# Dealing the large matmuls of k and V between the small matmul groups of a windowed attention

## The chip, the cores and the metric

The kernel runs on one core of one Trainium2 chip. The metric is the device time of one execution in microseconds; lower is better. Engines are named as in the profile: PE is TensorE (PEld is its weight loading), DVE is VectorE, ACT is ScalarE, POOL is GpSimd, SP is SyncE, which here only issues DMAs.

## The reference, cut to what matters

The input is `x` of 2 x 1024 tokens by 128 features. A layer norm and a small linear attention run first, then a layer norm and a six-layer block, and a last layer norm. The six layers take nearly all of the time. Each one is

```python
def attn_layer(x, Wqkv, qs, ksc, Wo):          # 16 heads of 64
    q, k, v = split(x @ Wqkv)
    q, k = l2norm(q) * qs, l2norm(k) * ksc
    q = q * cos * scale + rotate_half(q) * sin * scale
    k = k * cos / scale + rotate_half(k) * sin / scale
    # windows of 32 queries, each against its own window and the one before
    attn = softmax(where(mask, -max, (q @ k.T) * 8))
    return (attn @ v) @ Wo

for i in range(6):
    x = attn_layer(shift_tokens(x), ...) + x
    x = ffn_layer(shift_tokens(x), ...) + x     # layer norm, 128 -> 2 x 341, gelu gate, 341 -> 128
```

## The kernel before

The 2048 tokens are 16 tiles of 128, so six layers are `NT` = 96 tiles `g`. The tiles run through a software pipeline of slots `s`; each engine's program walks through the slots in an order written out by hand, and the engines meet only at semaphores. In slot `s` the heads 0 to 7 (h = 0) and 8 to 15 (h = 1) of tile `s` are projected, tile `s - 1` gets its transposes, its V and its scores, tile `s - 2` has its probabilities transposed, and tile `s - 3` gets the product with V and the output projection. The feed-forward layer of a chunk of four tiles is spread over the four slots k = 0 to 3 (`ffn_down`, `ln_variance`, `ln_spread`, `ln_centre`, `gate`, `value`).

PE's order in a slot is: `qk(s, 0)`, `transposes(s - 1, 0)`, `av(s - 3)`, `transposes(s - 1, 1)`, `qk(s, 1)`, `v(s - 1)`, `out_transposes(s - 3)`, `scores(s - 1)`, `prob_transposes(s - 2)`, `project(s - 3)`.

- `qk` and `v` are large matmuls: for each of two PSUM banks three products of 128 x 128 weights with 512 columns (high by high, high by low, low by high), six in all, through the helper `split_mm`. The trace shows six instructions for each call.
- `av` (the product with V) and `scores` are small matmuls: 64 calls each of a 64 x 32 stationary tile and 64 columns, in `PAIRS` = 8 groups of 8 calls. A call is two matmul instructions in the trace, so a group is 16. `scores` begins with two matmuls of the mask (128 x 128 weights, 512 columns) into the same two banks.
- PSUM has eight banks, `ps[:, 0]` to `ps[:, 7]`. Both halves of `qk` write banks 0 and 1. So `qk(s, 1)` waits for `prod_done[0]`: ACT squares the banks (`square`, line 433) and DVE then forms the two rotary products (`products`, lines 679 and 683).
- Both halves of `transposes` write banks 4 and 5, so the second waits for `t_evac[0]`, the two ACT copies `evac_t` (lines 449 and 450). `v` and `prob_transposes` use banks 4 and 5 too. `scores` uses 2 and 3, `av` and `out_transposes` 6 and 7.
- POOL adds the two rotary products (`add`, line 326), refines the inverse norms (`newton_step`, lines 331 to 337) and scales (`scale`, line 345); `transposes(s - 1, h)` waits for `scaled[h]`.
- ACT's order in a slot is `square(s, 0)`, `evac_t` twice, `square(s, 1)`, `exp_rest`, `evac_v(s - 1)`, `inverse_guess(s)` (lines 438 and 442), `evac_o`, `evac_p`, `exp_bank`. DVE's is `subtract(s - 2)`, `residual`, `sums`, `products(s, 0)`, a square sum, `outputs(s - 3)`, a square sum, `bounded(s)`, `products(s, 1)`, `minima(s - 1)`.
- SP copies V to HBM and reads it back in windows (`place`, line 234), once the previous `av` is done.
- `out_transposes(g)` reads `prob[:, g % 2]`, and `subtract(g + 2)` writes it again. Before the change PE's own order keeps them apart.

Of the kernel before, what the change touches and what calls it, by code (L numbers as in the profile page):

```python
# [11 lines left out]
P = 128  # L12
# [7 lines left out]
TPC = CH // P  # L20
# [3 lines left out]
HALF = INNER // 2  # L24
# [6 lines left out]
NT = DEPTH * TILES  # L31
# [17 lines left out]
def program(nc, x, Wq, bq, Wk, bk, Wv, bv, Wo, bo, Wqk6, Wv6, Wo6, qk_scale, ln_g, ln_b,  # L49
            W1, b1, W2, b2, c_mats, c_rot, c_mask, x1_keep, v_keep, out):  # L50
    ctx = ExitStack()
    with ctx:
# [18 lines left out]
        x_hl = sb("x_hl", [P, 2, 2, CH], F32R)  # L71

        wqk = sb("wqk", [P, 2, 2, 2, 2 * HALF], F32R)
        w_raw = sb("w_raw", [P, 2 * HALF])
        wv = sb("wv", [P, 2, 2, INNER], F32R)
# [35 lines left out]
        ps = ctx.enter_context(nc.psum_tensor("ps", [P, 8, CH], F32))  # L111
# [29 lines left out]
        def raw(l, i):  # L141
# [27 lines left out]
        v_done, v_evac, v_kept, av_done, on_done, ot_done, o_evac, y_done, xmid_done = map(  # L169
            sem, ["v_done", "v_evac", "v_kept", "av_done", "on_done", "ot_done", "o_evac", "y_done", "xmid_done"])  # L170
# [415 lines left out]
        def _(dve):  # L586
# [74 lines left out]
            for c in range(CHUNKS):  # L661
                b, col = chunk_cols(c)
# [42 lines left out]

            def subtract(g):
                dve.wait_ge(mn_done, g + 1)
                ve.tensor_tensor(prob[:, g % 2, 0:PAIRS, :], ps[:, 2, :].rearrange("p (a n) -> p a n", n=2 * WIN),
                                 mn[:, 0:PAIRS].unsqueeze(2).broadcast_to([P, PAIRS, 2 * WIN]),
                                 ALU.subtract).then_inc(sub_done, 1)  # L710
# [102 lines left out]
        def _(pe):  # L813
            te = nc.tensor

            def mm(o, lhsT, rhs, start=True, stop=True, **kw):
                return te.matmul(o, lhsT, rhs, start=start, stop=stop, **kw)  # L817
# [79 lines left out]
            ln4(1, lambda c: ysb[:, c], la_ysb)  # L897
            ln4(2, x1_chunk, la_x1)

            def split_mm(o, hl, lo, w, col):  # L900

                mm(o, hl[:, 0, lo:lo + P], w[:, 0, col:col + HALF], stop=False)
                mm(o, hl[:, 0, lo:lo + P], w[:, 1, col:col + HALF], start=False, stop=False)
                return mm(o, hl[:, 1, lo:lo + P], w[:, 0, col:col + HALF], start=False)

            def qk(g, h):
                l, c = g // TILES, g // TPC
                if g % TILES == 0:
                    pe.wait_ge(wlo_done, 3 * l + h + 1)
                if h == 0 and g % TPC == 0:  # L910
                    pe.wait_ge(xlo_done, c + 1)

                if h:
                    pe.wait_ge(prod_done[0], g + 1)
                elif g:
                    pe.wait_ge(prod_done[1], g)
                for a in range(2):
                    ins = split_mm(ps[:, a, :], x_hl[:, c % 2], (g % TPC) * P, wqk[:, l % 2, h], a * HALF)
                ins.then_inc(qk_done[h], 1)

            def transposes(g, h):
                if h:
                    pe.wait_ge(t_evac[0], g + 1)
                elif g >= 2:
                    pe.wait_ge(pt_evac, g - 1)
                pe.wait_ge(scaled[h], g + 1)
                for a in range(2):
                    for i in range(4):
                        ins = tr(ps[:, 4 + a, i * P:(i + 1) * P], rotA[:, g % 2, h, a * HALF + i * P:a * HALF + (i + 1) * P])
                ins.then_inc(t_done[h], 1)  # L930

            def scores(g):
                pe.wait_ge(t_evac[0], g + 1)
                pe.wait_ge(t_evac[1], g + 1)
                if g:
                    pe.wait_ge(sub_done, g)
                    pe.wait_ge(expB_done, g)
                first = g % TPB == 0
                for e in range(2):

                    mm(ps[:, 2 + e, :], ident_b[:], mask[:, 0 if first else 1, :].unsqueeze(1).broadcast_to([P, PAIRS, 2 * WIN]),
                       stop=False, skip_group_check=True)
                o = (g % 3) * P
                for a in range(PAIRS):
                    for w in range(NW):
                        for e in range(2):
                            def part(j0, n, col):
                                return mm(ps[WIN * w:WIN * w + WIN, 2 + e, a * 64 + j0:a * 64 + j0 + n],
                                          qT[64 * e:64 * e + 64, a, WIN * w:WIN * w + WIN],
                                          kT[64 * e:64 * e + 64, a, col:col + n],  # L950
                                          start=False, stop=True, skip_group_check=True)
                            if w or (o and not first):
                                ins = part(0, 2 * WIN, o + WIN * (w - 1))
                            else:
                                if not first:
                                    part(0, WIN, 3 * P - WIN)
                                ins = part(WIN, WIN, o)
                ins.then_inc(s_done, 1)

            def v(g):  # L960
                l, c = g // TILES, g // TPC
                if g % TILES == 0:
                    pe.wait_ge(wlo_done, 3 * l + 3)
                pe.wait_ge(t_evac[1], g + 1)
                for h in range(2):
                    ins = split_mm(ps[:, 4 + h, :], x_hl[:, c % 2], (g % TPC) * P, wv[:, l % 2], h * HALF)
                ins.then_inc(v_done, 1)

            def prob_transposes(g):
# [8 lines left out]
            def av(g):  # L978
                pe.wait_ge(pt_evac, g + 1)
                pe.wait_ge(placed, PLACED * (g + 1))  # L980
                for m in range(PAIRS):
                    for w in range(NW):
                        for r in range(2):
                            ins = mm(ps[WIN * w:WIN * w + WIN, 6 + r, m * HD:(m + 1) * HD],
                                     PT[64 * r:64 * r + 64, m, WIN * w:WIN * w + WIN],
                                     Vw[64 * r:64 * r + 64, w, m * HD:(m + 1) * HD], skip_group_check=True)
                ins.then_inc(av_done, 1)

            def out_transposes(g):
# [67 lines left out]
            def slot(s):  # L1057
                k, c = s % 4, s // 4
                late = 0 <= c - 2 < NC
                if k == 0 and 0 <= c - 3 < NC:  # L1060
                    ffn_down(c - 3, s)
                if k == 1 and late:
                    ln_variance(c - 2)
                if k == 2 and late:
                    gate(c - 2, 2, s)
                    gate(c - 2, 0, s)
                if k == 3 and late:
                    value(c - 2, 1, s)
                if s < NT:
                    qk(s, 0)  # L1070
                if k == 1 and late:
                    ln_spread(c - 2)
                if k == 3 and late:
                    value(c - 2, 0, s)
                if 0 <= s - 1 < NT:
                    if k == 2 and late:
                        pe.wait_ge(gelu_done, NB * (c - 2) + 2)
                    if k == 3 and late:
                        pe.wait_ge(hm_done, NB * (c - 2) + 1)
                    transposes(s - 1, 0)  # L1080
                if 0 <= s - 3 < NT:
                    if k == 0 and c >= 3:
                        pe.wait_ge(xout_done, c - 2)
                    if k == 1 and late:
                        pe.wait_ge(lnm_done, c - 1)
                    if k == 2 and late:
                        pe.wait_ge(gelu_done, NB * (c - 2) + NB)
                    if k == 3 and late:
                        pe.wait_ge(hm_done, NB * (c - 2) + NB)
                    if s > 3:  # L1090
                        pe.wait_ge(xmid_done, s - 3)
                    av(s - 3)
                if 0 <= s - 1 < NT:
                    transposes(s - 1, 1)
                if s < NT:
                    qk(s, 1)
                if 0 <= s - 1 < NT:
                    v(s - 1)
                if 0 <= s - 3 < NT:
                    out_transposes(s - 3)  # L1100
                if 0 <= s - 1 < NT:
                    scores(s - 1)
                if 0 <= s - 2 < NT:
                    prob_transposes(s - 2)
                if k == 0 and late:
                    ln_centre(c - 2, s)
                if 0 <= s - 3 < NT:
                    project(s - 3)
                if k == 1 and late:
                    gate(c - 2, 1, s)  # L1110
                if k == 2 and late:
                    value(c - 2, 2, s)
# [88 lines left out]
```

## Time and profile before

| | |
|---|---|
| median of 3 runs | 1925.47 us (1920.12 to 1925.59) |
| the profiled execution | 1929.67 us, its span 1927.9 us |
| granted TensorE clock, mean | 0.95 of full speed |
| instructions | 74238 |
| PE busy | 1682.0 us, 87% of the span |
| DVE busy | 1325.8 us, 69% |
| ACT busy | 1137.1 us, 59% |
| POOL busy | 1057.6 us, 55% |

Busy time counts matmuls whose ends are modelled and which overlap, so a busy PE is not PE at its peak. What an instruction group really takes is read from the start of one group to the start of the next.

### The profile page before, as it was taken

What the parts mean: (1) busy time and instruction counts of PE and PEld (TensorE: products, weight loads), DVE (VectorE), ACT (ScalarE), POOL (GpSimd) and SP (SyncE); (2) the same over time, 40 slices, a digit from 0 to 9 for tenths busy, and PEclk for the clock granted to TensorE, in tenths of its full rate; (3) what the DMA queues carried; (4) which work ended last, traced back from release to release, by engine and by line L of the source; (5) the groups of instructions that cost most, each with busy time, mean ns of one, the idle gap of its engine ahead of it and who ended that gap; (6) DMA issues with size and microseconds to landing.
All of it is one profiled execution on the core that took longest, in us unless ns stands there. A gap on an engine that the chain in (4) does not pass through costs nothing.

```text
span 1927.9 us, 74238 instructions
## 1 busy us (share of the span) xinstructions
PE 1682.0 (87%) x33124; PEld 1327.2 (69%) x33124; DVE 1325.8 (69%) x1586; ACT 1137.1 (59%) x2212; POOL 1057.6 (55%) x899
## 2 busy tenths in 40 slices
PE   7668998989888899999998899889999989998976
PEld 5357777767677777677777677767777677776763
DVE  3547877767666777777777677767877767766732
ACT  3236675666565665666664665655765665664632
POOL 2346665665555656566665556555666656555500
PEclk8769999999999999999999999999999999999988
DMA  3004444344343443454343443434453433442330
GB/s 108 28 18 111 111 117 108 91 101 109 81 118 95 109 94 91 110 129 106 87 106 84 106 119 98 104 78 107 111 129 87 106 91 84 107 95 77 101 78 22
DMA packets 95437, 183.65 MB, mean 95 GB/s; under 512 B 10024, under 2 KB 29440, under 8 KB 95104
## 3 DMA queue, kind: packets, MB, share of 16 engines
q1 hardware_dynamic: 95120, 178.91, 36.7%
q8 instruction: 262, 4.29, 0.9%
q14 instruction: 55, 0.45, 0.1%
HBM read 126.45 MB, written 52.56 MB: 93 GB/s over the span
## 4 chain that ended last, share of the span: by engine, by line
PE 55%; issue 16%; DVE 11%; ACT 10%; POOL 8%; DMA 0%; POOLq 0%; DVEq 0%; SPq 0%; ACTq 0%
PE ps L817 42%; PE ps L820 13%; ACT sq L433 4%; DVE rotB L683 4%; DVE ssum L715 2%; POOL rotA L345 2%; POOL rotA L326 2%; DVE nrm L689 2%; ACT prob L460 1%; ACT gl L513 1%; POOL wqk L309 1%; DVE gl L752 1%; ACT L508 1%; ACT L515 1%; POOL ln_r L350 1%
## 5 line engine op out<-in xcount | busy, mean ns | idle before, releaser
L326 POOL TENSOR_TENSOR rotA<-rotA,rotB 128x1024 f32<-128x1024 f32 x192 | 457.0, 2380 | 389.0 <-DVE rotB L683 389.0
L345 POOL TENSOR_TENSOR rotA<-rotA,rinv 128x1024 f32<-128x1024 f32 x192 | 365.5, 1904 | 9.8
L817 PE MATMUL ps<-wqk,x_hl 128*128 128x512 f32 x1152 | 342.0, 432 | 23.4 <-DVE rotB L683 21.5
L433 ACT ACTIVATE sq<-ps 128x1024 f32<-128x1024 f32 x192 | 197.2, 1027 | 218.5 <-PE ps L817 218.2
L679 DVE TENSOR_TENSOR rotA<-ps,rot_tab 128x1024 f32<-128x1024 f32 x192 | 234.7, 1222 | 118.8 <-ACT sq L433 118.5
L689 DVE TENSOR_REDUCE nrm<-sq 128x16 f32<-128x1024 f32 x192 | 233.2, 1215 | 81.6 <-ACT sq L433 81.6
L817 PEld LDWEIGHTS ps<-wqk,x_hl 128*128 128x128 f32 x1152 | 210.4, 191 | 103.0 <-issue 40.8
L449 ACT ACTIVATE qT<-ps 128x512 f32<-128x512 f32 x192 | 114.8, 598 | 209.6 <-PE ps L820 209.6
L820 PE MATMUL ps<-mats,rotA 128*128 128x128 f32 x1552 | 212.0, 280 | 27.2 <-ACT kT L450 16.9
L683 DVE TENSOR_TENSOR rotB<-ps,rot_tab 128x1024 f32<-128x1024 f32 x192 | 233.3, 1215 | 0.0
L820 PE MATMUL ps<-mats,prob 128*128 128x128 f32 x1536 | 215.2, 285 | 15.6 <-issue 12.9
L817 PEld LDWEIGHTS ps<-oT,wo 128*128 128x128 f32 x1536 | 203.0, 211 | 32.1 <-issue 30.8
L817 PE MATMUL ps<-oT,wo 128*128 128x128 f32 x1536 | 209.3, 294 | 16.5 <-issue 15.4
L820 PEld LDWEIGHTS ps<-mats,rotA 128*128 128x128 f32 x1552 | 176.6, 143 | 59.0 <-ACT kT L450 22.1
L480 ACT ACTIVATE PT<-ps 128x1024 f32<-128x1024 f32 x96 | 98.4, 1025 | 198.5 <-PE ps L820 198.5
L817 PE MATMUL ps<-kT,qT 64*32 64x64 f32 (+1 forms) x13184 | 157.5, 221 | 62.2 <-issue 62.2
L820 PEld LDWEIGHTS ps<-mats,prob 128*128 128x128 f32 x1536 | 180.0, 145 | 43.7 <-issue 19.9
L817 PEld LDWEIGHTS ps<-kT,qT 64*32 64x32 f32 x13184 | 137.1, 105 | 102.1 <-issue 102.1
L460 ACT ACTIVATE prob<-ps,mn 128x64 f32<-128x64 f32 x768 | 168.0, 341 | 2.9 <-DVE mn L703 2.6
L817 PE MATMUL ps<-Vw,PT 64*32 64x64 f32 x12288 | 147.4, 229 | 23.0 <-DVE gl L752 10.4
L331 POOL TENSOR_TENSOR newt<-rinv 128x32 f32<-128x32 f32 x96 | 23.1, 240 | 253.4 <-ACT rinv L442 253.4
L817 PEld LDWEIGHTS ps<-Vw,PT 64*32 64x32 f32 x12288 | 129.7, 107 | 44.6 <-issue 20.0
(124 smaller groups left out, 2434.6 us busy)
## 6 DMA issues: line engine op xcount, KB each, us to landing
Vw<-v_keep SPq DMA_DIRECT2D x192, 512.0 KB, 6.7
v_keep<-Vs SPq DMA_DIRECT2D x96, 512.0 KB, 4.7
rot_tab<-in_c_rot SPq DMA_DIRECT2D x48, 128.0 KB, 6.3
w_raw<-in_c_wqk SPq DMA_DIRECT2D x11, 512.0 KB, 4.6
wo<-in_c_wo SPq DMA_DIRECT2D x6, 512.0 KB, 7.8
w_raw<-in_c_wv SPq DMA_DIRECT2D x5, 512.0 KB, 4.2
w<-in_c_w SPq DMA_DIRECT2D x6, 342.0 KB
kT<-in_L_attn_x SPq DMA_DIRECT2D x4, 256.0 KB, 4.6
```

The lines of the kernel that those rows point to most:

```text
L326: gp.tensor_tensor(rotA[:, g % 2, h, :], rotA[:, g % 2, h, :], rotB[:, h, :], ALU.add).then_inc(add_done[h], 1)
L345: gp.tensor_tensor(qk, qk, rinv[:, h, :].unsqueeze(2).broadcast_to([P, HEADS, HD]), ALU.mult).then_inc(scaled[h], 1)
L433: ac.activation(sq[:], ps[:, 0:2, :].rearrange("p a n -> p (a n)"), ACT.Square).then_inc(sq_done[h], 1)
L449: ac.activation(qT[:, 4 * h:4 * h + 4, :], ps[:, 4, :].rearrange("p (a n) -> p a n", a=4), ACT.Copy)
L460: ins = ac.activation(prob[:, g % 2, i, :], ps[:, 3, a * 64:a * 64 + 64], ACT.Exp, bias=mn[:, i:i + 1], scale=-1.0)
L480: ac.activation(PT[:].rearrange("p a n -> p (a n)"), ps[:, 4:6, :].rearrange("p a n -> p (a n)"), ACT.Copy).then_inc(pt_evac, 1)
L679: ve.tensor_tensor(rotA[:, g % 2, h, :].rearrange("p (a h d) -> p a h d", a=2, d=HD), qk, tab[:, 0, :].rearrange("p (a d) -> p a d", a=2). ...
L683: ve.tensor_tensor(rotB[:, h, :].rearrange("p (a h d) -> p a h d", a=2, d=HD), swapped, tab[:, 1, :].rearrange("p (a d) -> p a d", a=2).un ...
L689: ve.tensor_reduce(nrm[:, h, :], sq[:].rearrange("p (a d) -> p a d", d=HD), AX.X, ALU.add).then_inc(nrm_done[h], 1)
L715: ve.tensor_reduce(ssum[:], prob[:, g % 2], AX.X, ALU.add).then_inc(sum_done, 1)
L817: return te.matmul(o, lhsT, rhs, start=start, stop=stop, **kw)
L820: return te.matmul(o, i, ident, start=True, stop=True, is_transpose=True)
```

## The change

PE's order in a slot becomes: `qk(s, 0)`, `transposes(s - 1, 0)`, `transposes(s - 1, 1)`, then `av(s - 3)` and `qk(s, 1)` dealt into each other, then `scores(s - 1)` and `v(s - 1)` dealt into each other, `out_transposes(s - 3)`, `prob_transposes(s - 2)`, `project(s - 3)`. A new helper `beside` takes in turn one part of each: one group of 8 small calls, one large matmul, one group, one large matmul, and so on. There are 8 groups and 6 large matmuls, so the last two groups follow each other. The number of matmuls and their operands are the same. `v` now ends at the end of `scores` and `qk(s, 1)` at the end of `av`. As `scores` now comes ahead of `out_transposes`, DVE's `subtract(g)` gets a wait for `ot_done`.

```diff
             def subtract(g):
                 dve.wait_ge(mn_done, g + 1)
+                if g >= 2:
+                    dve.wait_ge(ot_done, g - 1)
...
-            def split_mm(o, hl, lo, w, col):
-
-                mm(o, hl[:, 0, lo:lo + P], w[:, 0, col:col + HALF], stop=False)
-                mm(o, hl[:, 0, lo:lo + P], w[:, 1, col:col + HALF], start=False, stop=False)
-                return mm(o, hl[:, 1, lo:lo + P], w[:, 0, col:col + HALF], start=False)
+            def split_part(o, hl, lo, w, col, i):
+
+                return mm(o, hl[:, i // 2, lo:lo + P], w[:, i % 2, col:col + HALF], start=(i == 0), stop=(i == 2))
...
             def qk(g, h):
...
-                for a in range(2):
-                    ins = split_mm(ps[:, a, :], x_hl[:, c % 2], (g % TPC) * P, wqk[:, l % 2, h], a * HALF)
+                hl, lo, w = x_hl[:, c % 2], (g % TPC) * P, wqk[:, l % 2, h]
+                for i in range(6):
+                    ins = split_part(ps[:, i // 3, :], hl, lo, w, i // 3 * HALF, i % 3)
+                    yield
                 ins.then_inc(qk_done[h], 1)
...
+            def beside(*parts):
+
+                parts = list(parts)
+                while parts:
+                    for part in list(parts):
+                        if next(part, True):
+                            parts.remove(part)
...
             def scores(g):          # and av(g): a yield after each of the 8 groups
...
+                    yield
                 ins.then_inc(s_done, 1)
...
             def v(g):
...
-                for h in range(2):
-                    ins = split_mm(ps[:, 4 + h, :], x_hl[:, c % 2], (g % TPC) * P, wv[:, l % 2], h * HALF)
+                hl, lo, w = x_hl[:, c % 2], (g % TPC) * P, wv[:, l % 2]
+                for i in range(6):
+                    ins = split_part(ps[:, 4 + i // 3, :], hl, lo, w, i // 3 * HALF, i % 3)
+                    yield
                 ins.then_inc(v_done, 1)
...
                 if s < NT:
-                    qk(s, 0)
+                    beside(qk(s, 0))
...
                     transposes(s - 1, 0)
+                    transposes(s - 1, 1)
...
-                    av(s - 3)
+                beside(*([av(s - 3)] if 0 <= s - 3 < NT else []), *([qk(s, 1)] if s < NT else []))
                 if 0 <= s - 1 < NT:
-                    transposes(s - 1, 1)
-                if s < NT:
-                    qk(s, 1)
-                if 0 <= s - 1 < NT:
-                    v(s - 1)
+                    beside(scores(s - 1), v(s - 1))
                 if 0 <= s - 3 < NT:
                     out_transposes(s - 3)
-                if 0 <= s - 1 < NT:
-                    scores(s - 1)
                 if 0 <= s - 2 < NT:
                     prob_transposes(s - 2)
```

## Rows read from the trace of the kernel before

**Rows 1.** Stretches of the span: busy us and count of each engine, clock, DMA.

```profile
100.00:150.00 50.00, 30.16 (x241) 23.83 (x240) 25.32 (x28) 16.37 (x31) 24.80 (x20) 0.70 0.13 32
800.00:1200.00 400.00, 362.00 (x7517) 288.36 (x7516) 293.50 (x353) 253.41 (x501) 239.17 (x203) 0.98 0.42 105
```

**Rows 2.** The chain that ended last, by engine.

```profile
PE 55%; issue 16%; DVE 11%; ACT 10%; POOL 8%; DMA 0%; POOLq 0%; DVEq 0%; SPq 0%; ACTq 0%
```

**Rows 3.** Timeline of one slot: start us, us, engine line operation, count, idle before.

```profile
1035.14 1.03 PE L820 MATMUL ps<-mats,rotA 128*128 128x128 f32 x8
1036.10 1.48 PE L817 MATMUL ps<-Vw,PT 64*32 64x64 f32 x128
1036.73 0.60 ACT L450 ACTIVATE kT<-ps 128x512 f32<-128x512 f32 x1
...
1037.51 1.09 PE L820 MATMUL ps<-mats,rotA 128*128 128x128 f32 x8
1037.53 1.22 DVE L683 TENSOR_TENSOR rotB<-ps,rot_tab 128x1024 f32<-128x1024 f32 x1
...
1038.80 1.65 PE L817 MATMUL ps<-wqk,x_hl 128*128 128x512 f32 x6 [0.19 <-DVE rotB L683]
...
1040.29 1.53 PE L817 MATMUL ps<-wv,x_hl 128*128 128x512 f32 x6
...
1041.66 1.04 PE L820 MATMUL ps<-mats,prob 128*128 128x128 f32 x8
```

**Rows 4.** PE alone around the scores of an earlier slot, the same columns.

```profile
1006.40 0.59 PE L817 MATMUL ps<-mask,ident_b 128*128 128x512 bf16 x2
1006.92 1.48 PE L817 MATMUL ps<-kT,qT 64*32 64x64 f32 x128
1008.33 1.09 PE L820 MATMUL ps<-mats,prob 128*128 128x128 f32 x8
1009.26 1.95 PE L817 MATMUL ps<-oT,wo 128*128 128x128 f32 x16
```

**Rows 5.** PE from 1006.92 to 1007.17 us: the second mask matmul, the first small ones.

```profile
1006.61 0.38 PE L817 MATMUL ps<-mask,ident_b 128*128 128x512 bf16 x1
1006.92 0.45 PE L817 MATMUL ps<-kT,qT 64*32 64x64 f32 x32
```

**Rows 6.** PE's last small matmuls up to 1008.34 us, and its first transpose behind them.

```profile
1007.94 0.46 PE L817 MATMUL ps<-kT,qT 64*32 64x64 f32 x24
1008.33 0.33 PE L820 MATMUL ps<-mats,prob 128*128 128x128 f32 x1
```

**Rows 7.** The longest kind of gap inside a small group, from PE's timeline at 968 us.

```profile
969.37 1.38 PE L817 MATMUL ps<-kT,qT 64*32 64x64 f32 x117
973.33 0.33 PE L817 MATMUL ps<-kT,qT 64*32 64x64 f32 x11 [2.58 <-issue]
```

**Rows 8.** PE's groups by form: busy us, mean ns, idle before and its releasers.

```profile
L817 PE MATMUL ps<-kT,qT 64*32 64x64 f32 x11008 | 156.3, 226 | 52.0 <-issue 52.0
...
L817 PE MATMUL ps<-Vw,PT 64*32 64x64 f32 x12288 | 147.4, 229 | 23.0 <-DVE gl L752 10.4 <-issue 8.7 <-DVE xn L747 1.0
...
L817 PE MATMUL ps<-kT,qT 64*32 64x32 f32 x2176 | 64.9, 198 | 10.2 <-issue 10.2
```

**Rows 9.** POOL and ACT in the slot of group 3.

```profile
1041.93 1.02 ACT L474 ACTIVATE Vs<-ps 128x1024 f32<-128x1024 f32 x1
...
1043.03 0.23 ACT L438 ACTIVATE lnn<-nsq 128x32 f32<-128x32 f32 x1
...
1043.60 0.24 POOL L331 TENSOR_TENSOR newt<-rinv 128x32 f32<-128x32 f32 x1 [2.37 <-ACT rinv L442]
...
1044.89 1.90 POOL L345 TENSOR_TENSOR rotA<-rotA,rinv 128x1024 f32<-128x1024 f32 x1
...
1046.76 2.35 POOL L326 TENSOR_TENSOR rotA<-rotA,rotB 128x1024 f32<-128x1024 f32 x1
```

**Rows 10.** A POOL group of the weights' low parts, over the whole span.

```profile
L309 POOL TENSOR_TENSOR wqk<-w_raw,wqk 128x1024 fp32r<-128x1024 f32 x11 | 26.0, 2361 | 0.0
```

More of the change, by code:

```diff
@@ L986, in av @@
                                      Vw[64 * r:64 * r + 64, w, m * HD:(m + 1) * HD], skip_group_check=True)
+                    yield
                 ins.then_inc(av_done, 1)
```

## The prediction

> **What bounds the kernel now.** I read the page's busy shares first, then the stretches, then the chain, and then PE's own timeline. In the middle of the span PE is busy for 362 of 400 us at a granted clock of 0.98, and no other engine passes 294 us [rows 1]. The chain that ended last lies on PE for 55% and on "issue" for 16%; no other engine has more than 11% [rows 2]. So the slots are bound by PE: what adds to PE's own order adds to the time, unless it takes the place of a wait. The view that decides is the timeline, read from the start of one group to the start of the next, because the durations shown overlap.
>
> There the reader sees four things. First, `av` sits in a shadow. `qk(s, 1)` starts at 1038.80, when DVE's second rotary product (1037.53 + 1.22 = 1038.75) is done, and until then PE has done the first transposes, `av` and the second transposes [rows 3]. Second, 128 small matmuls take 1.41 us from their first start to the start of the next group (1006.92 to 1008.33) [rows 4]. Third, they aren't evenly spaced: 32 of them have started 0.25 us after the first, 0.0078 us each [rows 5], while all 128 take about 1.26 us up to the last start (1.41 less the 0.15 below), 0.0099 us each. Fourth, going from a full 128 x 128 matmul to a small one and back has a price of its own, worked out next.
>
> **The price of going between the two kinds.** Way in: the second mask matmul starts 1006.61 and has 512 columns; the first small one starts 1006.92, 0.31 us later [rows 5]. Between full matmuls of 512 columns the distance is 0.21 (mask to mask, 1006.40 to 1006.61 [rows 4, 5]) to 0.25 (six of `qk` in 1038.80 to 1040.29 [rows 3]); I take 0.22. So the way in costs 0.09. Way out: the last of the small starts lies about 0.15 us ahead of the first transpose at 1008.33 (the row's 24 shown as 0.46 end at 1008.40, and a small one lasts 0.22, so the last starts near 1008.18 [rows 6]). A small one's own share at this point would be about 0.05 (0.0078 for one of eight that run together), which leaves about 0.09. Then the first full matmul behind the small ones is longer by 0.05: 1.09 for the eight transposes here against 1.04 for eight behind full matmuls [rows 3, 4]. Together 0.09 + 0.09 + 0.05 = 0.23 us for one trip in and out.
>
> The Trainium skill, "TensorEngine Tiling (Array Packing)", section "Key Properties", says that changing the tiling mode, as against the tile, drains the engine. By that rule each of the dealt positions pays, and the sum is the one below; if the rule held only between some modes, the term of the trips would shrink towards nothing. The trace agrees, as the 0.09 us stand there where no semaphore is waited for.
>
> **The change part by part.**
>
> *Trips.* Before, a slot has two trips: into and out of `av`, into and out of `scores`. After, `av` and `scores` are each cut into seven stretches (six single groups and one of two), so there are 14 trips: 12 more.
>
> *av and qk(s, 1).* The first group runs in the shadow. From the moment of `prod_done[0]`: six large matmuls of 0.22 + 0.05, five groups between them of 0.09 in + 16 x 0.0078 = 0.12 + 0.09 out, then 0.09 in, the last 32 small ones 0.25, and 0.09 out: 1.62 + 1.50 + 0.43 = 3.55 us. Before, 1.49 stood here (1038.80 to 1040.29 [rows 3]). This is +2.06. It has two causes: six trips more, and `av`, which was free in the shadow, now stands on the path.
>
> *scores and v.* From the first small start: six times (0.12 + 0.09 + 0.27 + 0.09) = 3.42, then 0.25 + 0.09: 3.76 us. Before: `v` 1.37 (1040.29 to 1041.66 [rows 3]) + `scores` 1.41 [rows 4] = 2.78. This is +0.98. What such an order can give back, small matmuls that start at 0.0078 instead of 0.0099 because their instructions stand ready, is in these figures: 128 x 0.0021 = 0.27 us in each of the two.
>
> Over 96 tiles: 96 x (2.06 + 0.98) = +292 us.
>
> *Second transposes right behind the first.* They wait for the copies of the first. In group 3 these end at 1036.73 + 0.60 = 1037.33, so the transposes would start near 1037.4 instead of 1037.51, end 0.9 later, and the first group of `av` would be through by 1038.6, still ahead of the 1038.75 of `prod_done[0]` [rows 3]. Cost nothing; DVE's products are the cover. With that cover gone it would be the idle time between 1036.0 and 1037.4, at most 1.3 us in a slot.
>
> *Gaps inside the small groups.* PE waits inside them for "issue", up to 2.58 us at once in the row [rows 7]: 52.0 + 10.2 us in `scores`, 8.7 in `av`, 70.9 us in all [rows 8]. No semaphore is waited for. They come where 256 instructions pass in 1.3 us; dealt, the same ones take 3.6. Bounds: all of the 70.9 comes back, or nothing. I take three quarters, -53 us, because a stall that is only late instructions shrinks by the 2.3 us that the group is longer, and most of the gap in the row is shorter than that.
>
> *DVE's new wait.* `subtract` waits for `mn_done`, 1.2 us of reduction behind the scores, and now for eight transposes behind the same scores (0.15 + 0.87). Both come together; nothing. Behind it stand `residual`, `sums` and `products`, which need `project` and a new `qk` anyway. The wait of ACT's `exp_bank` for the same semaphore is old.
>
> *ACT and POOL.* `inverse_guess` stands behind `evac_v` on ACT. Before, it began 2.74 us after `qk(s, 1)` ended (1043.03 less 1040.29) [rows 3, 9]. After, `v` ends with the deal: 0.34 (last small ones) + 0.52 (masks, 1006.40 to 1006.92 [rows 4]) + 3.4 = 4.3 us after `qk(s, 1)`, the copy takes 1.02 more [rows 9], so it begins near 5.4, late by 2.7. POOL's Newton steps (1.29, 1043.60 to 1044.89), scale (1.87), add (2.35) and scale (1.90) [rows 9] end at 5.4 + 0.57 + 7.41 = 13.4 us after `qk(s, 1)`. PE comes to the second transposes at 0.34 + 0.52 + 3.76 + 0.93 + 0.87 + 1.79 (project, 1009.26 on, by the row's 1.95 less its overlap) + 1.79 + 0.96 (qk and first transposes) + 1.2 (copies) = 12.2, and with some 2.6 of feed-forward matmuls at 14.8. So 1.4 us are spare. A weights' low part of 2.36 [rows 10] in 3 slots of 16 eats that: 18 x 0.9 = +16 us. SP's `place` waits for `av` later, but its loads have a whole slot.
>
> Sum: 292 - 53 + 16 = +255 us on the profiled 1929.7 us: 2185. The profiled run stands 4.2 us over the median of 1925.5, so against the median it is 2180 us, 13% slower.
>
> **The rivals.**
>
> *A. The trips cost nothing beside large matmuls (faster).* The large ones and the small ones would then overlap: what was seen at the masks and the transposes would be particular to these. A large matmul costs 0.22, and the two deals become 6 x 0.22 + 5 x 0.12 + 0.25 = 2.17 (+0.68) and 2.29 + 0.15 (-0.34): +0.34 us in a slot, +33 us, and with all stalls gone (-71) the time is 1888 us. The point from which it decides is a trip under 0.03 us (38 us over 96 x 12). Against it: 0.09 was seen both ways. The Trainium skill, "TensorE: Matmul & The Clock Gate", section "The mechanism", has weight loads pulled ahead of matmuls in flight where row groups don't conflict or the background buffer is free; by that the deal would hide loads, at the time of this rival. The trace speaks against it at the change of kind, where load and matmul start together.
>
> *B. Trips at half price.* With 0.12 a trip the sum loses 12 x 0.11 x 96 = 127 us: about 2050 us.
>
> *C. ACT and POOL become the bound.* If `evac_v` holds the guess back by 1 us more than worked out, PE waits some 0.5 us in each slot: +48, about 2228 us. For it: POOL's chain has only 1.4 us to spare.
>
> *D. The clock.* Where PE was busy for 30 of 50 us, the granted clock was 0.70, against 0.98 where it was busy for 90% [rows 1]. If the deals ran at 1.2 GHz, their 12 x 0.22 = 2.6 us of large and some 1.5 us of small matmuls in a slot would double: +4.1 us in a slot, +390 us, about 2570 us. Against it: PE has no longer pauses than before.
>
> **How the numbers follow.** The forecast holds 0.70, A 0.07, B 0.08, C 0.10, D 0.05. Low end of the unknown costs: no exposed load (12 x 0.05 x 96 = -58), all stalls back (-18), no POOL wait (-16): 2088. High end: small ones at 0.0099 throughout (+52) and no stall back (+53): 2285. The range is 2050 to 2270: the forecast but for its top, C, and the edge of B. About 0.3% is what a measurement tells from no change. Faster: 0.06 of A. Same: 0.02, the rest of A and the bottom of B. Slower: 0.92.
>
> **What the changed profile would show.** In a slot between `prod_done[0]` and the masks 3.6 us, behind the masks 3.8 us up to the transposes; each small group of 16 starts 0.31 us behind the large matmul's start; each large one some 0.15 us behind the last small one; gaps by "issue" in the small groups well under 71 us; a clock of 0.97 or so in the middle; ACT's line 438 later in the slot. The prediction is wrong if the large matmul streams while small ones start (A), if a trip measures near 0.1 (B), or if PE waits long for line 345 (C).

## The result, and the profile after

The changed kernel takes 2468.59 us (median of 5 runs, 2453.59 to 2470.74) against 1920.92 us for the kernel before on the same chip. The ratio is 1.2818, 95% interval 1.2777 to 1.2859: 548 us slower, where +255 us was forecast. The direction was right, the size was not, and the time lies outside the range. Among the experiments below, one execution each of e7, e9 and e12 stands apart from the others of its kernel (2159, 3249 and 3084 us); the medians given for them include it, and the ratios, which go by the fast executions alone, do not.

The profile after: the chain, PE's two kinds of large matmuls and the waits of the second transposes, then the small ones. Columns as in groups 2 and 8.

```profile
span 2451.8 us, 74332 instructions
...
PE 2143.2 (87%) x33124; PEld 1383.3 (56%) x33124; DVE 1331.8 (54%) x1586; ACT 1138.8 (46%) x2212; POOL 1053.0 (43%) x899
...
PE 64%; ACT 11%; POOL 9%; issue 9%; DVE 5%; DMA 0%; POOLq 0%; DVEq 0%; ACTq 0%; SPq 0%
...
L819 PE MATMUL ps<-wqk,x_hl 128*128 128x512 f32 x1152 | 499.4, 504 | 15.8 <-DVE rotB L683 13.0
...
L822 PE MATMUL ps<-mats,rotA 128*128 128x128 f32 x1552 | 229.2, 296 | 158.9 <-ACT kT L450 137.1
...
L819 PE MATMUL ps<-wv,x_hl 128*128 128x512 f32 x576 | 316.6, 550 | 0.0
...
L819 PE MATMUL ps<-kT,qT 64*32 64x64 f32 (+1 forms) x13184 | 264.8, 235 | 3.3 <-issue 3.3
L819 PE MATMUL ps<-Vw,PT 64*32 64x64 f32 x12288 | 256.0, 243 | 1.8 <-DVE xn L749 1.0
```

DVE, ACT and POOL do the same work in the same time; only PE's busy time has grown, by 461 us, with the same 33124 matmul instructions. The gaps by "issue" inside the small groups, 70.9 us in [rows 8], are 3.3. And 137.1 us are a wait of the transposes for ACT's copies that took 16.9 us before. PE's waits of this kind, before and then after (us in total, times, longest):

```profile
PE ps L820 <- ACT kT L450: 16.9, 17, 1.4
...
PE ps L822 <- ACT kT L450: 137.1, 89, 2.7
```

PE's timeline at the start of a dealt stretch answers to [rows 3]:

```profile
1224.89 1.03 PE L822 MATMUL ps<-mats,rotA 128*128 128x128 f32 x8
...
1227.14 1.09 PE L822 MATMUL ps<-mats,rotA 128*128 128x128 f32 x8 [1.22 <-ACT kT L450]
...
1228.16 0.34 PE L819 MATMUL ps<-Vw,PT 64*32 64x64 f32 x16
...
1228.64 0.47 PE L819 MATMUL ps<-wqk,x_hl 128*128 128x512 f32 x1
...
1229.05 0.34 PE L819 MATMUL ps<-Vw,PT 64*32 64x64 f32 x16
...
1229.32 0.49 PE L819 MATMUL ps<-wqk,x_hl 128*128 128x512 f32 x1
...
1229.74 0.34 PE L819 MATMUL ps<-Vw,PT 64*32 64x64 f32 x16
```

Read the starts. A group of 16 takes 0.27 us to the large matmul behind it (1229.05 to 1229.32), and the large one takes 0.42 to 0.43 to the next small one (1229.32 to 1229.74). The cycle is 0.70 us, where 0.57 was forecast. Among their own kind the 16 small ones would take 0.12 and the large one 0.22, so neither runs in the other's time.

A slot of another kind, PE alone, with ACT's gelu ahead of its copies:

```profile
1270.21 1.03 PE L822 MATMUL ps<-mats,rotA 128*128 128x128 f32 x8
1273.90 1.47 PE L822 MATMUL ps<-mats,rotA 128*128 128x128 f32 x8 [2.65 <-ACT kT L450]
...
1275.69 0.79 PE L819 MATMUL ps<-wqk,x_hl 128*128 128x512 f32 x1
1276.42 0.47 PE L819 MATMUL ps<-Vw,PT 64*32 64x64 f32 x16
1276.81 0.79 PE L819 MATMUL ps<-wqk,x_hl 128*128 128x512 f32 x1
```

The pause is 2.65 us, and behind it the cycle is 1.12 us. On ACT, a gelu ends at 1270.53; a load of its function table (1.28 us) and the square (1.02) follow, and the second copy ends at 1273.85. The stretches before, in and after these deals, with the granted clock as the eighth number (behind the five busy times):

```profile
1249.00:1273.00 24.00, 20.83 (x342) 13.52 (x339) 12.97 (x16) 15.45 (x28) 12.85 (x11) 1.00 0.29 72
1273.90:1290.90 17.00, 17.00 (x278) 8.22 (x278) 7.29 (x8) 3.11 (x5) 2.36 (x1) 0.52 0.30 65
1291.00:1320.00 29.00, 27.29 (x369) 18.99 (x369) 17.91 (x23) 14.15 (x33) 15.00 (x16) 0.93 0.26 74
```

The clock went to 1.2 GHz after the pause and stayed there through the 17 us of both deals, 20.5 us in all by its own record. In the kernel before, a fall behind a pause of 2.45 us was over after 3.4 us, with the projection's full matmuls running:

```profile
504.60 0.30 PE L817 MATMUL ps<-kT,qT 64*32 64x64 f32 x3 [2.45 <-issue]
...
506.10:509.50 3.40, 3.40 (x16) 3.10 (x15) 1.11 (x4) 3.40 (x10) 2.24 (x2) 0.50 0.02 5
509.60:530.00 20.40, 19.92 (x349) 15.08 (x348) 17.08 (x22) 10.18 (x21) 9.51 (x8) 1.00 0.37 97
```

From the clock's records of the two traces, between the starts of slots 4 and 95: before, 24 falls of 3.4 us each, 82 us; after, 33 falls, 379 us, of which 17 falls of 10 us or more hold 321. A time at the slow clock isn't a time lost: what runs there takes about twice as long.

The starts in both traces, slots 8 to 93, give this account of a slot in us (mean, and median where it differs):

| stretch of PE's order | before | after |
|---|---|---|
| first `qk` to second `qk` | 6.38 | 6.82 |
| second `qk` to the masks (before: `qk`, `v`, `out_transposes`) | 3.78 | 4.82 (4.33) |
| masks to the next transposes | 2.82 (1.94) | 5.81 (5.14) |
| the rest (after: with `out_transposes`, 0.87) | 5.20 | 6.26 |
| slot | 18.18 | 23.71 |

### The profile page after: what moved, and what is told of

The parts are those of the page before. It is cut to its first block, busy times and chain, and to the rows that moved or that the text cites. A ratio compares the mean times of both kernels' runs of the same rounds, so it can differ in the third digit from the quotient of the medians.

```text
span 2451.8 us, 74332 instructions
## 1 busy us (share of the span) xinstructions
PE 2143.2 (87%) x33124; PEld 1383.3 (56%) x33124; DVE 1331.8 (54%) x1586; ACT 1138.8 (46%) x2212; POOL 1053.0 (43%) x899
## 4 chain that ended last, share of the span: by engine, by line
PE 64%; ACT 11%; POOL 9%; issue 9%; DVE 5%; DMA 0%; POOLq 0%; DVEq 0%; ACTq 0%; SPq 0%
PE ps L819 54%; PE ps L822 10%; POOL rotA L345 3%; POOL rotA L326 3%; ACT oT L487 2%; DVE rotB L683 2%; ACT gl L513 1%; ACT prob L460 1%; ACT kT L450 1%; ACT sq L433 1%; DVE ssum L717 1%; DVE rotA L679 1%; ACT L508 1%; POOL wqk L309 1%; POOL ln_r L350 1%
## 5 line engine op out<-in xcount | busy, mean ns | idle before, releaser
L819 PE MATMUL ps<-wqk,x_hl 128*128 128x512 f32 x1152 | 499.4, 504 | 15.8 <-DVE rotB L683 13.0
L822 PE MATMUL ps<-mats,rotA 128*128 128x128 f32 x1552 | 229.2, 296 | 158.9 <-ACT kT L450 137.1
L725 DVE TENSOR_TENSOR prob<-ps,rsum 128x1024 f32<-128x1024 f32 x96 | 117.5, 1224 | 408.6 <-PE ps L819 408.6
L819 PE MATMUL ps<-wv,x_hl 128*128 128x512 f32 x576 | 316.6, 550 | 0.0
L822 PEld LDWEIGHTS ps<-mats,rotA 128*128 128x128 f32 x1552 | 192.0, 152 | 203.4 <-ACT kT L450 166.4
L819 PEld LDWEIGHTS ps<-wqk,x_hl 128*128 128x128 f32 x1152 | 227.7, 200 | 131.1 <-issue 57.0
L474 ACT ACTIVATE Vs<-ps 128x1024 f32<-128x1024 f32 x96 | 98.3, 1024 | 400.3 <-PE ps L819 400.3
L819 PE MATMUL ps<-kT,qT 64*32 64x64 f32 (+1 forms) x13184 | 264.8, 235 | 3.3 <-issue 3.3
L819 PE MATMUL ps<-Vw,PT 64*32 64x64 f32 x12288 | 256.0, 243 | 1.8 <-DVE xn L749 1.0
L819 PEld LDWEIGHTS ps<-oT,wo 128*128 128x128 f32 x1536 | 186.5, 196 | 45.6 <-ACT oT L487 27.9
```

The source lines that it names most:

```text
L474: ac.activation(Vs[:], ps[:, 4:6, :].rearrange("p a n -> p (a n)"), ACT.Copy).then_inc(v_evac, 1)
L725: ve.tensor_tensor(prob[:, g % 2].rearrange("p (r m) d -> p r m d", r=2), ps[:, 6:8, :].rearrange("p r (m d) -> p r m d", d=HD), rsum[:].r ...
L822: return te.matmul(o, i, ident, start=True, stop=True, is_transpose=True)
```

## The experiments

All times are medians beside runs of the kernel before on the same chip; "slow" is the time at 1.2 GHz, counted as above (82 us before, 379 after); "gaps" are all of PE's waits for issue (102 us before, 12 after). For all but e11 and e12 the diff is against the changed kernel. `in_turn` runs its parts one behind the other.

**e1: the order alone, nothing dealt.**

```diff
-                beside(*([av(s - 3)] ...), *([qk(s, 1)] ...))
+                in_turn(*([av(s - 3)] ...), *([qk(s, 1)] ...))
...
-                    beside(scores(s - 1), v(s - 1))
+                    in_turn(scores(s - 1), v(s - 1))
```

> The order of the changed kernel, but nothing dealt: av, then qk(s, 1), then scores, then v, each whole. Theory T (the trips between small and large matmuls cost the time, 0.36 us each at full clock, 12 more in a slot): only av leaves the shadow, about 0.9 us in a slot, so 1921 + 90 = 2010 us (1960 to 2060), granted clock again about 0.95. Theory O (the order costs it: second transposes that wait for ACT's copies, the inverse guess behind a late copy of V, PE's pauses and the clock that falls with them): at least half of the 548 us stay, 2200 us or more.

Measured 2273.62 us, ratio 1.1809 (1.1764 to 1.1853); slow 236, gaps 173. That is within what theory O expected. Theory T fails as the whole story: 347 us come without a trip more. From the first to the second `qk` it is 8.30 us instead of 6.38, gaps grow, and the transposes behind V's copy are late.

**e2 and e3: one deal each** (`in_turn` in the second place, or in the first).

> The changed kernel with only av and qk(s, 1) dealt; scores, then v, each whole. T: six trips fewer, 0.36 x 6 x 96 = 207 us and their share of the slow clock: about 2220 us (2170 to 2270), and gaps by issue in scores come back. O: within 80 us of the changed kernel's 2469.

> The changed kernel with only scores and v dealt; av, then qk(s, 1), each whole. T: the same six trips fewer, about 2220 us (2170 to 2270). O: the late copy of V (v ends with the deal) is still there, so this one stays near 2469, and e2, where v also ends late, too; e1 the same.

Measured 2359.56 us, 1.2278 (1.2214 to 1.2343), and 2278.87 us, 1.1836 (1.1773 to 1.1899). Neither expectation holds: e3 lies 9 us above T's range, and e2 between T's and O's. e3 equals e1 (5 us apart): its six trips are paid for, in the main, by fewer gaps (90 instead of 173), less slow clock (147 instead of 236) and no wait of the transposes for V's copy (0.7 instead of 18.6). e2 has the long falls: 18 of 10 us or more, 208 us of 273; e3 has one. So the long falls go with the deal right behind the pause.

**e4: the same deals in turns of two large matmuls.**

```diff
+            def take(part, n):
+                return part is not None and all(not next(part, True) for _ in range(n))
...
+                dealt(av(s - 3) ..., qk(s, 1) ..., ((3, 2), (3, 2), (2, 2)))
...
+                    dealt(scores(s - 1), v(s - 1), ((3, 2), (3, 2), (2, 2)))
```

> The changed kernel with the same two deals, in turns of three, three and two small groups and two large matmuls each: 6 stretches of small matmuls in a slot instead of 14. T: 8 trips fewer, 0.36 x 8 x 96 = 276 us, and some of the slow clock: about 2160 us (2110 to 2220). The timeline will show where the 0.43 us of a lone large matmul lie: in the start of the first of the pair (then first to second 0.33 or more and second to small 0.31) or at its end. O: near 2469, as the order and the ends of v and qk(s, 1) are the same.

Measured 2246.93 us, 1.1673 (1.1621 to 1.1725); slow 171, gaps 50, one long fall. This is 27 us above T's range, and far from O's. PE's timeline:

```profile
1203.59 0.72 PE L819 MATMUL ps<-kT,qT 64*32 64x64 f32 x48
1204.24 0.73 PE L819 MATMUL ps<-wv,x_hl 128*128 128x512 f32 x2
1204.90 0.46 PE L819 MATMUL ps<-kT,qT 64*32 64x64 f32 x32
```

A pair takes 0.66 us (1204.24 to 1204.90). The starts within it are 0.34 and 0.32 apart, against 0.23 between large matmuls among themselves. So of a lone one's 0.43 some 0.11 stand at its start and 0.10 at its end. With eight trips fewer, the two dealt stretches fall from medians of 4.33 + 5.14 to 2.94 + 4.13 us: 2.40 us, 0.30 for each trip. A longer run of small matmuls also goes back to the slower rate: the 48 above take 0.65 us, 0.50 without the way out, 0.0106 each. Without this a trip comes to about 0.35.

**e5, e6, e7: the two steps of the order taken apart.** e5 and e7 keep `av` between the transposes; e5 deals `scores` and `v`, e7 has them whole, `scores` first. e6 is the order before but for the pair of transposes:

```diff
                     transposes(s - 1, 0)
+                    transposes(s - 1, 1)
...
+                in_turn(av(s - 3)); in_turn(qk(s, 1)); in_turn(v(s - 1)); out_transposes(s - 3); in_turn(scores(s - 1))
```

> The order of before up to qk(s, 1) (first transposes, av, second transposes, qk(s, 1), all whole), then scores and v dealt, then out_transposes. Theory P (two prices: a trip costs 0.35 us; and the second transposes right behind the first leave PE idle for 1.3 to 2.9 us in a slot, after which the clock falls and stays at 1.2 GHz while it deals): no such pause here, so the clock stays near 0.95; 6 trips more, 0.35 x 6 = 2.1 us, less 0.3 for evenly fed small ones and 0.7 for gaps by issue, plus 0.5 for the late copy of V: +1.6 us in a slot, about 2080 us (2040 to 2110). Rival Q (dealing by itself lets the clock fall): clock 0.92 or less and 2130 us or more.

> The order of before but for one step: the second transposes stand right behind the first and av behind them; qk(s, 1), v, out_transposes, scores and the rest as before, nothing dealt. P: the pause comes in every slot and av leaves the shadow; e1 had 1.9 us more from the first qk to the second, so about 2105 us (2060 to 2150), clock 0.93. Rival R (the pause lies in the shadow of DVE's products, and only av's 1.41 us less what was spare count, 0.9 us): about 2010 us, clock 0.95.

> As e5, with scores and then v each whole: the other step of the new order, without a trip more. P: v ends 1.9 us later, its copy no longer lies under the scores, and the transposes of the probabilities and the projection behind it wait 0.5 to 0.9 us; about 1985 us (1950 to 2020), and e5 less e7 is the price of the six trips less the gaps by issue, 70 to 150 us. Rival: the late copy costs nothing, within 15 us of 1921.

Measured: e5 2124.89 us, 1.1036 (1.0995 to 1.1077), clock 0.946, slow 123, no long fall, gaps 63. It misses P's range by 15 us; rival Q is out, as dealing `scores` and `v` without the pause makes no long fall. e6 2218.0 us, 1.1546 (1.1512 to 1.158), clock 0.916, slow 273, gaps 228. e7 2138.47 us, 1.1098 (1.1044 to 1.1152), slow 208, gaps 150. e6 and e7 lie 68 and 118 us above P's ranges: both steps of the order cost more than expected. In e6 the pause is seen in a slot like that of [rows 3]:

```profile
1011.07 1.04 PE L822 MATMUL ps<-mats,rotA 128*128 128x128 f32 x8
...
1013.32 1.09 PE L822 MATMUL ps<-mats,rotA 128*128 128x128 f32 x8 [1.22 <-ACT kT L450]
...
1013.47 1.22 DVE L683 TENSOR_TENSOR rotB<-ps,rot_tab 128x1024 f32<-128x1024 f32 x1
...
1014.35 1.17 PEld L819 LDWEIGHTS ps<-Vw,PT 64*32 64x32 f32 x110 [0.17 <-issue]
...
1017.46 0.41 PE L819 MATMUL ps<-Vw,PT 64*32 64x64 f32 x18 [1.78 <-issue]
```

The pause itself lies under DVE's product (until 1014.69), but `av`, whole, now comes behind it, and here with a gap of its own. In e7 the late copy of V shows behind `out_transposes`:

```profile
1054.90 1.09 PE L822 MATMUL ps<-mats,prob 128*128 128x128 f32 x8 [0.24 <-ACT Vs L474]
...
1056.19 2.05 PE L819 MATMUL ps<-oT,wo 128*128 128x128 f32 x16 [0.20 <-ACT oT L487]
```

From the masks to the transposes e5 has a median of 5.14 and e7 of 3.45 us: 1.69 for six trips, less what the small ones gain; e5 is yet 14 us faster in all, since e7 has 87 us more of gaps and 85 us more at the slow clock.

**e8: scores in two halves.** Order of before, four groups of scores behind `qk(s, 1)`, then `v`, `out_transposes`, the other four.

> The order of before, with the scores cut in two halves: four groups right behind qk(s, 1), then v and out_transposes, then the other four. One trip more (0.35 x 96 = 34 us), no pause, v's copy still under small matmuls; the gaps by issue in scores (0.74 us in a slot of before, 71 us) should shrink by half or more, as 128 small ones no longer come at once. P: 1915 us (1890 to 1940), the only version of dealing that could pay. Rival (the gaps don't depend on how dense the small ones stand): 1950 to 1960 us.

Measured 2006.43 us, 1.0445 (1.0428 to 1.0461); gaps 115, slow 130. This is above both ranges. The gaps in `scores` grew from 62.2 to 85.1 us: halving a run of small matmuls at the same pace doesn't remove them, while the fine deals of the changed kernel have 3.3. Of the 85 us more, the trip is 34; beside it stand 48 us more at the slow clock, 13 more of gaps and 13 more of a wait of `ln_spread` for POOL (line 350, 38.8 us where it was 25.7).

**e9: the pause covered in part.**

```diff
                     transposes(s - 1, 0)
-                    transposes(s - 1, 1)
...
+                rest = av(s - 3) if 0 <= s - 3 < NT else None
+                take(rest, 4)
+                if 0 <= s - 1 < NT:
+                    transposes(s - 1, 1)
+                beside(*([rest] if rest else []), *([qk(s, 1)] if s < NT else []))
```

> The changed kernel, but four of av's eight groups stand whole between the first and the second transposes, and only the other four are dealt with qk(s, 1) (the last two large matmuls follow each other). 12 stretches of small matmuls instead of 14; the order behind is the changed kernel's. Theory P (prices of trips, and the uncovered pause whose fall of the clock lasts through the dealt stretches): from prod_done to the masks 4 x 0.70 + 2 x 0.24 = 3.3 us instead of 4.3, -96 us; the pause is covered for 0.7 us, the clock has hardly any fall of 10 us or more (17 of them, 321 us, in the changed kernel) and about 0.37 of 230 us at the slow clock come back, -85: about 2290 us (2240 to 2330). Rival (the clock falls because of the dealing itself): falls of 10 us or more stay, 2370 us.

Measured 2228.46 us, 1.1566 (1.1508 to 1.1623), 240 us under the changed kernel and 12 us below P's range; slow 109, no long fall. From the second `qk` to the masks 2.99 us instead of 4.82, and 5.44 instead of 5.81 behind the masks with the same dealing there. The part taken from the dealt stretch gives 1.41 us of this (medians 4.33 to 2.92), 135 us. PE's timeline shows what is left of the pause in a slot without gelu:

```profile
1198.24 0.86 PE L819 MATMUL ps<-Vw,PT 64*32 64x64 f32 x64
1199.53 1.09 PE L822 MATMUL ps<-mats,rotA 128*128 128x128 f32 x8 [0.43 <-ACT kT L450]
```

Over the whole span PE waits for these copies:

```profile
PE ps L822 <- ACT kT L450: 50.8, 56, 1.9
```

So the pause is shorter, 50.8 us in all instead of 137.1 and at most 1.9 instead of 2.7, and not gone. And e9 changes two things at once, as the dealt stretch behind it is shorter too.

**e10: the large matmuls in bf16.**

```diff
+            def bf16_part(o, i):
+                return mm(o, ident_b[:], ident_b[:].unsqueeze(1).broadcast_to([P, 4, P]), start=(i == 0), stop=(i == 2))
```

> The changed kernel with the large matmuls of k, that is of the second half of q and k, and of V replaced by as many of the same shape whose both operands are the bf16 identity, so these projections are left out; order, dealing and small matmuls are the same. It tells what of a trip is the weight load of the large matmul. By the mask's rows (second mask matmul 0.226 us behind the first where small ones stand ahead, against 0.216 otherwise) a bf16 load is all but hidden; in e4 the fp32r one shows 0.34 against 0.23. Expected: a lone large matmul takes 0.31 to 0.33 us instead of 0.43, the cycle 0.59 instead of 0.70, 12 x 0.11 x 96 = 127 us less: about 2330 us (2260 to 2360). Rival (the drain is all of it): cycle 0.70, 2469 us.

This kernel leaves out the projections of the second halves of q and k and of V. Measured 2253.15 us, 1.1697 (1.1639 to 1.1755), 7 us below the expected range; slow 164, two long falls.

```profile
1213.75 0.34 PE L819 MATMUL ps<-Vw,PT 64*32 64x64 f32 x16
1214.03 0.39 PE L819 MATMUL ps<-ident_b 128*128 128x512 bf16 x1
1214.34 0.34 PE L819 MATMUL ps<-Vw,PT 64*32 64x64 f32 x16
```

The lone large matmul takes 0.31 to 0.32 us instead of 0.43, the cycle 0.59. So 0.11 us of a trip go with the fp32r operands. Both operands were changed, but between full matmuls the type makes little difference (mask to mask 0.216 us, 0.23 in `qk` and `v`), and the weight load's own rows show 0.19 us for fp32r and 0.10 for bf16: it is the load, in the main. The time fell by 215 us, more than the 127 of the loads; with them went 215 us at the slow clock, which the expectation didn't count.

**e11 and e12: where the gaps by issue come from**, both against the kernel before.

```diff
-                                   [[INNER, 2 * WIN], [WIN * INNER, NW], [1, HALF]])
-                    sp.dma_start(Vw[64 * r:64 * r + 64], rows).then_inc(placed, 16)
+                                   [[INNER, 2 * WIN], [WIN * INNER, NW], [1, HD]])
+                    sp.dma_start(Vw[64 * r:64 * r + 64, :, 0:HD], rows).then_inc(placed, 16)
```

> The kernel of before, with the window reads of V cut to the first 64 of 512 columns of each half (an eighth of the bytes; the other columns of the windows are left as they stand, so their product with V is left out). It asks where the gaps by issue come from (102 us in the trace of before). Theory M (late instructions, because their fetch shares the DMA engines with V's transfers): the gaps fall to under 50 us, about 1870 us (1850 to 1895). Rival N (a matter of the instruction stream alone): gaps and time as before, 1921 us within 10.

This kernel leaves out most of the product with V. Measured 1832.14 us, 0.9515 (0.9481 to 0.9548), 18 us below M's range. The gaps are 25 us instead of 102, in scores 11.0 instead of 62.2:

```profile
L817 PE MATMUL ps<-kT,qT 64*32 64x64 f32 x11008 | 152.3, 226 | 10.9 <-issue 10.8
```

```diff
                 sp.wait_ge(v_evac, g + 1)
+                sp.wait_ge(s_done, g + 1)
                 sp.dma_start(v_keep[(t + 1) * P:(t + 2) * P], Vs[:]).then_inc(v_kept, 16)
```

> The kernel of before with one wait more on SP: V of a tile is written out only when the tile's scores are done (by s_done), some 1.5 us later, so that this transfer doesn't run beside the small matmuls of the scores. Nothing waits for it before the next slot. Theory M, which e11 bore out (gaps by issue shrink with V's traffic): part of the 62 us in scores comes back, 1895 us (1880 to 1912). Rival: the reads of V's windows, which start when av is done and last 6.7 us, are what delays the instructions: within 8 us of 1922.

Measured 1917.15 us, 0.9951 (0.9926 to 0.9975), gaps 92. It is faster than the kernel before by half a per cent. It lies in the rival's range (within 8 us of 1922) and outside M's, and the gaps in `scores` are 59.8 us instead of 62.2: when V is written hardly matters. e11 cut the reads alone, so the reads carry the effect of e11.

## Why the prediction was wrong, point by point

- **The price of a trip** failed, as a size: 0.23 us forecast, 0.35 to 0.36 measured (cycle 0.70, less 0.12 for the group and 0.22 for the large matmul). Two terms of it were too small. The last small matmul was given 0.05 us as its own share; its neighbours start 0.008 apart, so of the 0.15 up to the next full matmul 0.14 are the way out. And the exposed weight load was read from a transpose (0.05) where the fp32r matmul of 512 columns shows 0.11 (e4, e10). At full clock the two deals cost 4.33 - 1.49 = +2.84 and 5.14 - 1.94 - 1.37 = +1.83 us in a slot instead of +2.06 and +0.98: 156 us more over 96 slots.
- **"Second transposes: cost nothing"** failed. The argument from one slot holds for the path: where k is 0 or 3 the second `qk` starts as early as before (5.50 against 5.46, 6.42 against 6.45 us after the first), and the pause of 1.22 us lies within the 1.3 that the prediction named as idle time. But the slot read was one where ACT has no gelu. Where k is 2 the pause is 2.65 us and the second `qk` comes later (7.12 against 6.63 us; e9 has 6.83); where k is 1 the `ln_spread` waits on POOL and the pause comes on top. PE stands still 137.1 us for these copies in all. On the path they cost little; what they cost through the clock is the next point.
- **Rival D, the clock**, had a chance of 0.05 because "PE has no longer pauses than before". It has more of them and a longer one where k is 2, and there the dealt stretches mostly run at 1.2 GHz to their end (the second `qk` starts at the slow clock in 17 of the 21 such slots from 8 to 93). That is 0.49 + 0.67 = 1.16 us in a slot (means less medians in the account), 111 us. Both the pause and the fine deal behind it are needed. Without the pause e5 has no such fall, and with a shorter pause and a shorter deal e9 has none. With the pause as it was, e4 and e10, whose deals are coarser or quicker, have one and two, and e3, with `av` and `qk` whole behind it, has one, against 17. The single numbers of D were wrong; as a mechanism it is the second largest part of the miss.
- **The gaps by issue** came back nearly whole, 67.6 of 70.9 us where 53 was taken. The reason given, late instructions, is not shown: e11 shows that the gaps go with V's traffic, and e8 that halving a run of small matmuls doesn't shrink them.
- **ACT and POOL behind V's copy**: forecast 16 us. Measured in the account: +0.43 before the second `qk` (nearly all in the slots k = 1 and 2) and +0.19 in the rest, 60 us. In the slots k = 1 it is the wait of `ln_spread` for POOL (line 350), 43.7 us in all where it was 25.7; e9 (43.5) and e7 (44.9) have it too, so the pause doesn't make it. The 0.19 is a wait that the prediction left out: ACT's `evac_o` stands behind the late copy of V, and `project` waits for it (line 487), 23.7 us where it was 1.1. In e6, with `scores` in its old place, this one is 1.1 again.
- **Rivals A and B** fall with the timeline: no overlap, and a trip dearer than assumed. **Rival C**, a wait for POOL's line 345 in each slot, doesn't show: PE waits 20.4 us for it in all, 7.9 before.

The sum of a slot: 2.84 + 1.83 + 1.16 - 0.88 (gaps, mean less median before) + 0.43 + 0.19 = 5.57 us, against 5.53 counted; over 96 slots 535 of the 548 us.

What stays open: why the gaps grow when only the order changes (102 to 228 us in e6). V's transfers shift with the order, and e11 shows that they matter, but no run here ties a gap to a transfer. How much of the gain of e9 is the shorter pause and how much the shorter deal isn't separated. And e5 and e7 show that the costs of the order and of the deals don't add: the deals hide gaps which the order brings.

## What to carry to other kernels

Before small tiled matmuls are dealt between full ones, read two distances from the trace, small to full and full to small, and multiply their excess by the number of changes: here 0.35 us a trip, while better feeding could give 0.27 us in a whole group of 128. A step that looks covered in one slot must be read in each kind of slot, here also in the one where ACT runs the gelu first. And a pause that costs little on the path can still cost through the clock of what runs behind it.

## What the runs showed of the hardware

- A change between 64 x 32 tiles and the full array costs time both ways without any semaphore: 0.14 us out of the small ones, 0.10 into them, 0.11 more where the full matmul's weights are fp32r and 0.01 where they are bf16. The Trainium skill, "TensorEngine Tiling (Array Packing)", section "Key Properties", has such a change drain the engine. The traces of e4 and e10 agree, as each change has its price. The Trainium skill, "TensorE: Matmul & The Clock Gate", section "Weight-path perf modes", has a faster weight load for full 128-column weights that aren't fp32; by that rule most of the 0.11 would go with bf16, and e10 agrees (0.43 to 0.32).
- After pauses of 2.45 and 2.65 us the granted clock went to 1.2 GHz, one in each kernel. Behind the first, with full matmuls running, it was back at 2.4 GHz after 3.4 us; behind the second, with the finely dealt stretch, it stayed down for 20.5 us, and in the 17 us of both deals PE is shown as busy throughout.
- Less V traffic on the DMA engines (183.65 MB to 95.57) shortened PE's gaps by issue from 102 to 25 us and the kernel by 4.9%, with PE's program unchanged.
